# fp32 scores from plain copies, attention on un-normalised rows, message rounds without counts

**Trace summary.** One profiled execution on the slowest core, in us unless ns is written; L12 is line 12 of the kernel. 1 busy time (PEld: TensorE's weight loads), 2 busy tenths in 40 slices (PEclk: granted clock), 3 DMA queues, 4 the chain that ended last, 5 costly groups with the idle time before them and its releaser, 6 DMA issues.

```text
span 121.0 us, 2797 instructions; the slowest of 8 cores (118.5 to 121.0 us)
## 1 busy us (share of the span) xinstructions
PE 107.4 (89%) x833; PEld 59.5 (49%) x833; DVE 70.1 (58%) x206; ACT 67.5 (56%) x160; POOL 44.9 (37%) x58
## 2 busy tenths in 40 slices
PE   3959989979799798979959999997999999699992
PEld 1329867868697443435634552543344222144271
DVE  1465262085462558899059569961766598455441
ACT  4496667646665582571036877415677765446500
POOL 7441511040131084689004004600480399506500
PEclk9999999999999999998695999999999999999999
DMA  2994099920000000000000000000000000000011
GB/s 58 235 272 165 0 244 207 204 72 0 0 0 5 0 0 0 0 8 3 0 5 0 3 0 0 5 0 5 3 0 0 0 0 0 5 0 3 0 43 43
DMA packets 1758, 4.81 MB, mean 40 GB/s; under 512 B 208, under 2 KB 720, under 8 KB 1616
## 3 DMA queue, kind: packets, MB, share of 16 engines
q1 hardware_dynamic: 1744, 4.64, 14.7%
HBM read 4.37 MB, written 0.26 MB: 38 GB/s over the span
## 4 chain that ended last, share of the span: by engine, by line
PE 61%; DVE 13%; issue 9%; ACT 6%; POOL 5%; DMA 3%; DVEq 0%; ACTq 0%; POOLq 0%
PE PS L354 59%; DMA words_sb<-in_words 3%; POOL rstd_f L1348 2%; ACT hT L768 1%; POOL rstd_u L1348 1%; ACT square L768 1%; DVE rw L1213 1%; DVE mtok L1220 1%; DVE m L1218 1%; POOL rstd_a L1348 1%; DVE rw L1211 1%; DVE rtok L1072 1%; ACT xs L768 1%; PE PS L608 1%; PE PS L479 1%
## 5 line engine op out<-in xcount | busy, mean ns | idle before, releaser
L768 ACT ACTIVATE gring<-PS,sm 128x512 f32<-128x512 f32 x36 | 22.8, 682 | 11.9 <-PE PS L354 11.8
L354 PE MATMUL PS<-gring,w_sb 128*64 128x512 f32 x72 | 19.4, 617 | 0.7 <-DVE yacc L1239 0.7
L354 PE MATMUL PS<-idle 128*128 128x128 f16 (+2 forms) x125 | 16.6, 279 | 1.9 <-DVE idle L994 1.9
L354 PE MATMUL PS<-xs,w_hi 128*128 128x512 f16 x36 | 13.8, 383 | 0.2 <-DVE xs L1176 0.2
L354 PE MATMUL PS<-xs,w_lo 128*128 128x512 f16 x36 | 13.6, 379 | 0.0
L354 PEld LDWEIGHTS PS<-idle 128*128 128x128 f16 x125 | 9.6, 101 | 6.8 <-issue 4.1
L354 PEld LDWEIGHTS PS<-xs,w_hi 128*128 128x128 f16 x36 | 3.5, 97 | 12.6 <-issue 10.4
L1394 POOL TENSOR_TENSOR probs<-probs,decay 128x512 f32<-128x512 f32 x4 | 5.1, 1270 | 9.4 <-ACT probs L768 9.3
L1152 DVE TENSOR_TENSOR probs<-PS,decay 128x512 f32<-128x512 f32 x12 | 7.7, 679 | 1.0 <-PE PS L354 1.0
L1348 POOL TENSOR_TENSOR rstd_c<-ve_c,minus_half 128x2 f32<-128x2 f32 x4 | 2.7, 702 | 14.1 <-DVE ve_c L986 14.1
L768 ACT ACTIVATE qk_hi<-PS 128x512 f16<-128x512 f32 x8 | 4.5, 600 | 4.3 <-PE PS L354 4.3
(11 more groups left out here) (196 smaller groups left out, 237.6 us busy)
## 6 DMA issues: line engine op xcount, KB each, us to landing
w_raw<-in_w SPq DMA_DIRECT2D x2, 576.0 KB, 8.8
w_sb<-in_w SPq DMA_DIRECT2D x1, 576.0 KB, 11.3
tw<-in_towerw SPq DMA_DIRECT2D x1, 544.0 KB, 8.0
ids_sb<-in_ids SPq DMA_DIRECT2D x1, 512.0 KB, 9.0
wa<-in_attnw SPq DMA_DIRECT2D x1, 388.0 KB, 3.5
words_sb<-in_words SPq DMA_DIRECT2D x1, 320.0 KB, 3.4
cst<-in_consts SPq DMA_DIRECT2D x1, 272.0 KB, 8.2
tw<-in_towerw SPq DMA_DIRECT2D x1, 256.0 KB, 5.2
```

The costliest lines, as they stand in the source:

```text
L354: return nc.tensor.matmul(o, lhsT, rhs, start=start, stop=stop, skip_group_check=True)
L768: return nc.scalar.activation(o, i, f, **kw)
```

**Old kernel.**

| | us |
|---|---|
| time before, median of 2 runs | 121.93 (121.12 to 122.74) |
| the profiled execution's own time | 122.5 |
| its span, slowest core | 121.0 (cores: 118.5 to 121.0) |
| PE busy | 107.4 (89%) |
| PE weight load busy | 59.5 (49%) |
| DVE busy | 70.1 (58%) |
| ACT busy | 67.5 (56%) |
| POOL busy | 44.9 (37%) |
| chain that ended last: PE, DVE, issue, ACT, POOL | 61%, 13%, 9%, 6%, 5% |

**Computes.**

```
# three rounds
msgs = mlp2(concat[self, nbr(i-d)], ...)            # d = 0..4
agg  = (msgs * valid).sum(axis=2) / count           # count = min(i + 1, 5)
hmsg = ln(hmsg + mlp2(concat[hmsg, agg], ...))
# readout, 64 features a token
logits = ln(local + bc) @ head_w
# attention on layernorm(h): 8 heads of 8, chunks of 128 tokens
scores = einsum('bhcd,bhed->bhce', q, k) * mask     # mask = exp(-s * diff), causal
intra  = einsum('bhce,bhed->bhcd', scores, v)
inter  = einsum('bhcd,bhde->bhce', q * q_dec, S)
h = h + (intra + inter) @ w_proj + b_proj
# mixture on layernorm(h): shared expert + top 2 of 8
h = h + shared + routed
```

**Patch.** Queries and keys are copied plainly from PSUM to fp32 (two by ScalarE, two by VectorE), and a score is an fp32 matmul over 8 rows; the scores are issued in pairs of two slots in different row groups. The weights are multiplied once by a centring block, so that the rows' mean drops out, and the un-normalised rows are transposed. The reciprocal variance of a token is spread into a column by a GpSimd multiply and a small matmul (b_scales) and applied as ScalarE copies the values; rstd of the query's token is applied at the residual. The rounds keep hT as it is; the few messages of the first chunks are scaled by VectorE (scale_few), and gelu reads the sum from PSUM. ScalarE's order for the first half becomes squares and high parts interleaved, b_take, b_keys_copy, b_values_copy, score copies, a_high(1), two weight parts, output copies. The order of the lists and of the idle matmuls is changed with it.

```diff
...
-        qk_hi = sb("qk_hi", [P, HALVES, 4, QT], F16)
-        qk = sb("qk", [P, HALVES, 4, QT], F16)
+        qk = sb("qk", [P, HALVES, 4, QT])
...
+            def centre_attention_weights():
+
+                pe.wait_ge(s("ld_attn"), 16)
+                block = wa[:, W_CEN:W_CEN + P]
+                mm(centred(0), block, wa[:, 0:W_CUT])
+                mm(centred(W_CUT), block, wa[:, W_CUT:W_P]).then_inc(s("wa_centred"), 1)
...
-                pe.wait_ge(s("hcount_ready"), r + 1)
                 if r == 0:
                     pe.wait_ge(s("bx_ready"), 1)
-                mm(PS[:, B_AGG, 0:NCHUNK], tw[:, T_UA:T_UA + P], hcount[:, :], stop=False)
...
                 for d in range(LAGS):
-                    pe.wait_ge(s("t_g"), LAGS * r + d + 1)
+                    if d < WIN:
+                        pe.wait_ge(s("few_scaled"), WIN * r + d + 1)
+                    else:
+                        pe.wait_ge(s("t_g"), LAGS * (r + 1))
...
                 if r == ROUNDS - 1:
-                    local_rows()
+                    local_rows(0)
                 else:
-                    local_table(2 * r)
-                    keep_warm(warm_bank, WARM[1])
+                    local_table(4 * r)
                 pe.wait_ge(s("t_gu"), r + 1)
                 mm(PS[:, B_ROW, 0:DT], gu[:, :], u2c[:, :], start=False).then_inc(s("t_r"), 1)
-                if r < 2:
-                    local_table(2 * r + 1)
-                keep_warm(warm_bank, 2 * WARM[2] if r == 2 else WARM[2])
+                if r == ROUNDS - 1:
+                    local_rows(1)
+                else:
+                    for c in range(4 * r + 1, 4 * r + 4):
+                        local_table(c)
+                if r == 0:
+                    centre_attention_weights()
+                else:
+                    keep_warm(warm_bank, WARM[2])
                 pe.wait_ge(s("t_xc"), r + 1)
...
-
-            def b_queries_keys(h):
+            def a_transposes(h, k=0):
+                for c2 in PARTS[h][k]:
+                    pe.wait_ge(s("a_h"), C2 * h + c2 + 1)
+                    i = nc.tensor.transpose(PS[0:D, t1_bank(h, c2), c2 * P:(c2 + 1) * P], h_res[:, h, c2, :], ident)
+                i.then_inc(s("a_T"), 1)
+
+            def b_scales(h):
+
+                pe.wait_ge(s("spread_ready"), h + 1)
+                pe.wait_ge(s("ktok_ready"), h + 1)
+                mm(scale_cols(h), spread[:, h, :, :].rearrange("p c k -> p (c k)"), wa[:, W_COL:W_COL + NN]
+                   ).then_inc(s("scale_mm"), 1)
+
...
                 pe.wait_ge(s("wa_ready"), 1)
                 pe.wait_ge(s("xs1_lo"), parts_done(h))
-                for u in QK_ORDER:
+                for u in us:
                     if h == 1:
...
-            def b_scores(h, n):
-
...
+                        pe.wait_ge(*score_read(h, n - len(score_ring(h))))
                 for a in range(2):
-                    chunk = slice((2 * b + a) * CH, (2 * b + a + 1) * CH)
                     for g in range(2):
-                        i = mm(PS[:, score_bank(h, n), (2 * a + g) * CH:(2 * a + g + 1) * CH],
-                               qk[32 * j:32 * j + 32, h, 2 + g, chunk], qk[32 * j:32 * j + 32, h, g, chunk])
-                i.then_inc(s(f"scores{h}"), 1)
+                        for n in pair:
+                            b, row = n // 4, slot_row(n % 4, g)
+                            chunk = slice((2 * b + a) * CH, (2 * b + a + 1) * CH)
+                            i = mm(PS[:, score_bank(h, n), (2 * a + g) * CH:(2 * a + g + 1) * CH],
+                                   qk[row:row + DH, h, 2 + g, chunk], qk[row:row + DH, h, g, chunk])
+                            if a == 1 and g == 1:
+                                i.then_inc(s(f"scores{h}"), 1)
...
-            keep_warm(6, 13, 512, True)
-            a_transposes(0)
+            keep_warm(6, 3, 512, True)
+            a_transposes(0, 0)
+            keep_warm(6, 2, 512, True)
+            a_transposes(0, 1)
             keep_warm(6, 5, 512, True)
             b_queries_keys(0)
             b_values(0)
+            b_scales(0)
+            b_scores(0, 0)
+            b_scores(0, 2)
             b_later_queries(0)
-            b_take_high(0)
-            keep_warm(3, 4, 512, True)
-            for n in range(4):
-                b_scores(0, n)
+            a_transposes(1)
+            b_scores(0, 4)
+            b_outputs(0, 0, slice(0, 1))
             b_state(0)
-            b_scores(0, 4)
-            b_scores(0, 5)
-            b_outputs(0, 0, slice(0, 1))
+            b_outputs(0, 0, slice(1, 2))
             b_scores(0, 6)
-            b_outputs(0, 0, slice(1, 2))
-            b_scores(0, 7)
             b_outputs(0, 0, slice(2, 4))
             b_outputs(0, 1)
-            a_transposes(1)
+            b_queries_keys(1, QK_ORDER[:2])
             b_project(0)
-            b_queries_keys(1)
+            b_queries_keys(1, QK_ORDER[2:])
             b_values(1)
+            b_scales(1)
             b_later_queries(1)
+            keep_warm(2, 4, 256, True, 256)
             c_transposes(0)
-            b_take_high(1)
             keep_warm(2, 6, 256, True, 256)
...
-                if r > 0:
-                    w1_high(r - 1)
-                if r == 0:
-                    act.wait_ge(s("ld_attn"), 16)
-                    a(wa_hi[:, :], wa[:, :], ACT.Copy, scale=SW).then_inc(s("wa_high"), 1)
-                act.wait_ge(s("t_upre"), r + 1)
-                a(gu[:, :], upre[:, :], ACT.Gelu, bias=updb1_all[:, :]).then_inc(s("t_gu"), 1)
+                if r == 1:
+                    act.wait_ge(s("wa_centred"), 1)
+                    a(wa_hi[:, 0:W_CUT], centred(0), ACT.Copy, scale=SW)
+                    a(wa_hi[:, W_CUT:W_P], centred(W_CUT), ACT.Copy, scale=SW)
+                    a(wa_hi[:, W_R:W_END], wa[:, W_R:W_END], ACT.Copy, scale=SW).then_inc(s("wa_high"), 1)
...
+                a(gu[:, :], PS[:, B_AGG, 0:NCHUNK], ACT.Gelu, bias=updb1_all[:, :]).then_inc(s("t_gu"), 1)
                 act.wait_ge(s("t_r"), r + 1)
                 a(square[:, r, :], PS[:, B_ROW, 0:DT], ACT.Square, scale=DT ** -0.5, bias=eps_col[:, 0:1],
...
+            def b_take(h):
+
+                for u in QK_ACT:
+                    act.wait_ge(s(f"qk_mm{h}"), QK_ORDER.index(u) + 1)
+                    a(qk[:, h, u, :], PS[:, qk_bank(h, u), :], ACT.Copy).then_inc(s(f"qk_act{h}"), 1)
...
+            def b_values_copy(h):
+                act.wait_ge(s("scale_mm"), h + 1)
+                a(scale_e[:, h, :], scale_cols(h), ACT.Copy).then_inc(s("scale_ready"), 1)
+
...
+                act.wait_ge(s("scale_ready"), h + 1)
+                for n in range(NN):
+                    a(values(h)[:, n, :, :], PS[:, x_bank(h), n * D:(n + 1) * D].rearrange("p (k d) -> p k d", d=DH),
+                      ACT.Copy, scale=scale_e[:, h, n:n + 1]).then_inc(s("vx_ready"), 1)
...
-            inv = cst[:, C_INV:C_INV + CPB].rearrange("p (o n) -> p o n", o=1).broadcast_to([P, NB, CPB])
+            def scale_few(r, d):
+
+                few = pre[:, d, :].rearrange("p (b n) -> p b n", b=NB)[:, :, d:WIN]
+                factor = cst[:, C_FEW + d:C_FEW + WIN].rearrange("p (o n) -> p o n", o=1).broadcast_to([P, NB, WIN - d])
+                dve.wait_ge(s("t_g"), LAGS * r + d + 1)
+                tt(few, few, factor, ALU.mult).then_inc(s("few_scaled"), 1)
             def w1_low(k):
...
                 for d in range(1, LAGS):
                     tt(pre[:, d, :], PS[:, B_NBR, N0 - d:N0 - d + NCHUNK], a_sb[:, :], ALU.add).then_inc(s("t_pre"), 1)
-                dve.wait_ge(s("t_u"), r + 1)
-                tt(upre[:, :].rearrange("p (b n) -> p b n", b=NB),
-                   PS[:, B_AGG, 0:NCHUNK].rearrange("p (b n) -> p b n", b=NB), inv, ALU.mult).then_inc(s("t_upre"), 1)
-                if r > 0:
-                    w1_low(r - 1)
+                    if d == WIN - 1:
+                        scale_few(r, 0)
+                for d in range(1, WIN):
...
+            def a_stats(h):
+                dve.wait_ge(s("a_h"), C2 * h + C2)
+                stats_sums(f"a{h}", rows(h))
+
+            def a_inverse(h):
+
+                key = f"a{h}"
+                stats_merge(key)
+                stats_eps(key)
+                dve.wait_ge(s("stats_" + key), 1)
+                v.reciprocal(inv[:, h, :], ve[key][:, :]).then_inc(s("inv_ready"), 1)
             def normalize(h, key, x, cols=range(C2)):
                 dve.wait_ge(s(f"rstd_{key}{h}"), 2 if cols[0] else 1)
...
+            def b_take(h, us=QK_DVE):
                 for u in us:
-                    dve.wait_ge(s(f"qk_high{h}"), QK_ORDER.index(u) + 1)
-                    v.scalar_tensor_tensor(qk[:, h, u, :], qk_hi[:, h, u, :], sm[:, S_COL + 1 + u // 2:S_COL + 2 + u // 2],
-                                           PS[:, qk_bank(h, u), :], ALU.mult, ALU.add).then_inc(s(f"qk_ready{h}"), 1)
+                    dve.wait_ge(s(f"qk_mm{h}"), QK_ORDER.index(u) + 1)
```

(193 more changed lines are left out.)

67 lines of the change are left out of this document (26 added, 41 removed).

**Forecast.** A chain of handovers was taken to bound the kernel up to the first expert matmul at 68.81 us, then TensorE. 121.9 - 3.5 + 1.5 = 119.9, less some 0.3 for a higher clock, gave 119.6 us; range 117.2 to 122.3.

**Outcome.** Run time went up by 5.4%.

| | before | after |
|---|---|---|
| time, median | 122.44 us | 129.35 us |
| ratio, 95% interval | | 1.054 (1.047 to 1.060) |
| span of the profiled execution | 121.0 us | 127.6 us |
| median core span, profiled execution | 119.3 us | 126.0 us |
| granted clock, mean of a core | 0.972 to 1.000 | 0.946 to 0.959 |

The change makes the kernel 5.4% slower. The granted clock is the share of TensorE's full clock that was let through: 1.00 is 2.4 GHz and 0.50 is 1.2 GHz.

What follows compares the result with a forecast made beforehand.

Steps and rivals of the forecast that it cites:

- the clock in the first half: First half: 2.4 us of fp32 scores mostly hidden under VectorE's masks, outputs near 57; higher clock before 68.8 gains some 0.3.
- the second half's scores: After the first expert matmul, where TensorE is full: fp32 scores add 2.4 us, of which 1.5 were charged.
- The start of the sum: First expert matmul, at 68.81 us before the change: predicted near 65.3, 3.5 us earlier.
- Transposing the un-normalised rows: Before the first queries: transposes need only the second rstd_f power, so queries come at about 45.7 instead of 49.11, 3.4 us earlier.
- The strongest case against: Score matmuls: 8-row fp32 ones do not overlap, 13.7 us instead of 2, time about 125.8 us; slower had 0.14.

**Why the prediction was wrong.**

**The outcome.** A time of 119.6 us with a range up to 122.3 was forecast, and 129.35 us was measured. The main cause is the fp32 score matmuls over 8 rows: with nothing but their operands in fp16 the changed kernel took 121.94 us, a ratio of 0.997 to the kernel before instead of 1.054, so about 7 us lie there. The loss has three parts, which the core spans of the profiled executions show by their medians: 119.3 us before, 119.9 for the change with fp16 copies, 122.5 (a single execution) for the change with fp32 scores over 32 rows, filled with four equal copies, and 126.0 for the change itself, with 8 rows. So about 0.6 is the rest of the change, 2.6 the passes of fp32 (a lower bound, as the fp16 kernel ran at a clock of 0.97 to 0.99), and 3.5 the clock. Pooled over the executions behind the ratios the medians are 119.0, 119.6, 122.5 and 125.7, and the parts 0.6, 2.9 and 3.2.

**The step that failed: the clock in the first half.** The prediction hid the fp32 scores of the first half under VectorE's masks, had the outputs end near 57 us and the first expert matmul near 65.3, and counted the clock as a gain, "some 0.3 from a higher clock". The clock was a loss of 3.2 to 3.5 us. The plan itself was right at the full clock: with fp32 scores over 32 rows a core at 1.00 copied its outputs at 57.95 and began the experts at 65.74, and the one core of the changed kernel that kept its clock until 63.6 us began them at 65.1. The fall came 2.6 us after the first score matmul started; TensorE was busy all of that time, the first 1.7 us of it with 8-row matmuls, and the clock then stayed at 0.50 through ten microseconds in which TensorE never waited. Outputs that take 0.43 us for eight records at 1.00 took 0.66, a pair of scores 2.06 instead of 1.16, and the first expert matmul came at 69.3. The Trainium skill, in "TensorE: Matmul & The Clock Gate", section "What's actually happening", says that activity releases the throttle and that the gate follows how busy the engine has been; the run with the high and low split put back agrees for idle waits (1.09 to 1.45 busy of each 2 us ahead of its fall). But TensorE's busy time ahead of the fall is the same in the changed kernel as with scores over 32 rows, 7.11 of 8.00 us from 44 to 52, and only the depth differs: with 8 rows the clock fell on 13 of 16 profiled cores between 51.0 and 53.6 us (eight of the changed kernel, eight of the same with one GpSimd multiply moved), with 32 rows on none of eight before 64.

**The term that was too small: the second half's scores.** In the second half 1.5 us were charged for the fp32 scores, as a part of 2.4. The rate of a matmul was right, 0.11 us from start to start with two groups of rows in turn, but each group of eight also has a start and an end: a pair of slots, eight fp32 matmuls, takes 1.16 us at the full clock and one in fp16 0.40, so the four pairs cost 3.0 us more. All of it is seen: from the first expert matmul to the second half's outputs it is 12.4 us on core 0 before, 12.3 with fp16 copies, 15.3 with fp32. A stretch in which TensorE is busy 10.89 of 10.90 us has nothing to hide an addition under, and discounting it was wrong. (The row of column-tiled fp32 outputs, 32 records in 1.94 us, from which the prediction read the overlap, lay at a clock of 0.50; at 1.00 it takes 1.08.) The Trainium skill, in "FP8 and Floating Point Precision", section "TensorE Precision Notes", gives true fp32 four passes. An estimate from that, four times 128 columns at 2.4 GHz, is 0.21 us for a matmul alone and 0.11 with two groups of rows in turn; the measured 0.11 from start to start agrees.

**The start of the sum.** The gain of 3.5 us at the first expert matmul was taken from 68.81 us, on the slowest core, whose clock was 0.78 to 0.79 just ahead of it. On core 0, at 1.00, the same matmul was at 66.56. A fall of the clock on one core was counted as a gain of the change for all. At the full clock the true gain there is 1.1 us (65.44 with the high and low split put back and idle matmuls in the waits).

**What was right.** Transposing the un-normalised rows brings the queries 2.7 us forward and the scores 3.5. The strongest case against, 8-row matmuls that do not overlap at all, is not what happened: two row groups do share the time, with 16 records in 1.16 us. Its 125.8 us lay nearer the outcome than the forecast, but for another reason: that is luck.

**What eats the rest's gain.** The change also took TensorE's idle matmuls out between queries and scores, and made the scores wait for the reciprocal's path. With fp16 scores 32 rows deep and no filling, TensorE was busy 1.1 to 1.5 of each 2 us from 48 to 54, the clock was 0.50 from 54 to 60, and the ratio to before was 1.001; with twelve idle matmuls in those waits the clock stayed at 1.00 and the ratio was 0.992 (0.989 to 0.996). Another 1.35 us were lost on core 0 between the second half's outputs and the expert matmuls behind its transposes. VectorE's four operations there took 3.07 us, with two GpSimd multiplies beside them:

```profile
91.24 3.07 DVE L1161 TENSOR_SCALAR xn<-h_res,mv_c,rstd_c 128x64 f32<-128x64 f32 x4
91.77 2.49 POOL L1451 TENSOR_TENSOR g<-g,mb 128x512 f32<-128x512 f32 x2
```

Before they took 1.95, beside one:

```profile
85.36 1.95 DVE L1107 TENSOR_SCALAR xn<-h_res,mv_c,rstd_c 128x64 f32<-128x64 f32 x4
85.39 0.39 PE L354 MATMUL PS<-mT,ids_sb 128*128 128x128 f16 x4
85.53 1.28 POOL L1400 TENSOR_TENSOR g<-g,mb 128x512 f32<-128x512 f32 x1
```

The single instructions of these groups show how: a normalisation takes 0.31 us alone, but one that starts within 0.2 us behind the start of a GpSimd multiply takes 1.16 to 1.30 us and ends 0.05 us behind the multiply's end. So each multiply holds up one normalisation for its whole length, and what counts is how many of them start before the fourth normalisation does. With the second multiply moved behind GpSimd's step for the second half's router the four took 2.07 us, which shows the cause of the delay, but the time did not fall (ratio 1.064): on the core looked at TensorE waited 1.38 us for that router's steps on VectorE instead, and on six of eight cores the clock was at 0.50 for 3.4 us at that place, which no core of the changed kernel shows.

**What stays open.** Why three of the 16 profiled cores with 8 rows kept their clock until 63 us or later, with the same matmuls, is not shown, and no depth between 8 and 32 rows was tried. Nor is it shown why one core with 32 rows stayed at 0.50 from 66 to 83 us while TensorE was busy all the time, where two others came back after 3.4 us. A kernel with fp32 scores over 32 rows and filled waits was not run, so what fp32 scores cost at their best is not known.

**What to carry to other kernels.**

Replacing a low and high split in fp16 by plain fp32 saves work on VectorE and ScalarE and puts it on TensorE: price it where TensorE is the limit, in full, by a row of the same form. Look at what a matmul keeps at work, not only at how long it is busy: a run of shallow matmuls can cost the clock for the ten microseconds that follow. And before a gain is read from the slowest core, read its clock against the other cores.

**What was not expected of the hardware.**

- fp32 matmuls over 8 rows, two row groups in turn, TensorE busy in every record: granted clock 0.50 for 10 us, on seven of eight cores. The same over 32 rows: 1.00 on all eight until 64 us, and core spans 3.2 to 3.5 us shorter.
- A fall can last longer than the work around it explains: one core of eight with 32 rows was at 0.50 for 17 us, from 66 to 83, with TensorE busy 17.00 of 17.00 us. That is a single execution.
- Single idle fp16 matmuls of 128 rows, one after every four 8-row score matmuls, did not hold the clock on most cores (0.935 to 0.983 for the whole run), while filling plain waits did hold it on all cores until 63 us (0.984 to 1.000 for the whole run).
- Four VectorE operations of 128x64 took 1.22 us in the first half, where GpSimd had only its small powers of 128x2, 1.95 with one GpSimd multiply of 128x512 beside them and 3.07 with two: one that starts within 0.2 us behind a multiply's start takes 1.16 to 1.30 us instead of 0.31 and ends 0.05 us behind it.
